# Beginning every SBUF buffer at a multiple of 64 bytes in a kernel of windowed attention and routed experts

### Which function is being tuned?

```python
x = L0_attn_x
xn = _layernorm(x, axis=-1)
x = x + attention(xn, wq, bq, wk, bk, wv, bv, wo, bo, qn_w, kn_w) + ffn(xn, Wr, W1, W2)

# attention: rms-normed q and k, masked scores, then
masked_attn = where(invalid, 0, softmax(scores))
denom = mean(sigmoid(masked_attn), -1) + 0.5
fitness = 1.0 / (denom * sum(1.0 / denom, axis=2))
attn = softmax(scores + log(fitness)[..., None])
out = (attn @ v) @ wo + bo

# ffn: 8 experts, top 2
topk_vals, topk_idx = top_k(xf @ Wr.T, 2)
w = softmax(topk_vals)
sort_idx = argsort(topk_idx.reshape(-1)); rev = sort_idx // 2
chunks = xf[rev].reshape(8, S // 8, 256)          # equal chunks, S = 16384
eo = (gelu(chunks @ W1) @ W2).reshape(S, 256)
out = zeros.at[rev].add(eo * w_sorted[:, None])
```

### What does the change do?

Behind every tensor whose size per partition leaves 1 to 32 bytes over a multiple of 64, an unused tensor of 32 bytes per partition is taken. Sizes that leave such a rest: `scratch` (16,416 bytes), `minus_half`, `odd_i`, `owner`, `warm`, `stats`, `mv`, `places` and `toks`. No instruction is added or taken away.

```diff
@@ -50,6 +51,7 @@
     NG = NT // G4
     LN_EPS, RMS_EPS = 1e-5, 1.1920928955078125e-07
     NEG = -1.0e30
+    LINE = 64
 
@@ -63,7 +65,11 @@
     with ctx:
         def sb(name, shape, dt=F32):
-            return ctx.enter_context(nc.sbuf_tensor(name, shape, dt))
+            tensor = ctx.enter_context(nc.sbuf_tensor(name, shape, dt))
+            size = prod(shape[1:]) * (2 if dt == BF16 else 4)
+            if 0 < size % LINE <= LINE // 2:
+                ctx.enter_context(nc.sbuf_tensor(name + "_gap", [P, LINE // 8], F32))
+            return tensor
```

More of the change, by code:

```diff
@@ L3 @@
 from contextlib import ExitStack
+from math import prod
 P = 128
```

### Where does the old version spend its time?

The page is one execution under the profiler, slowest core; times in us unless marked ns, Lnnn a source line. Parts: engine busy times, 40 slices in busy tenths (PEclk is TensorE's granted clock), DMA queues, the critical chain, the costliest instruction groups (busy, mean ns, idle before and its releaser), DMA issues.

```text
span 1447.4 us, 42805 instructions
## 1 busy us (share of the span) xinstructions
PE 1303.7 (90%) x15407; PEld 1219.0 (84%) x15408; DVE 1092.0 (75%) x1950; ACT 1039.5 (72%) x3316; POOL 959.3 (66%) x925
## 2 busy tenths in 40 slices
PE   5757999999999999999999999999999999999900
PEld 5736999899998999898989999899989998999800
DVE  7696777877777777877777777777787777777688
ACT  4655777878787787877787788787777778777700
POOL 6306777777777777776777777777777777777500
PEclk8968999999999999999999999999999999999955
DMA  9601112110121112111120112111111112011099
GB/s 302 237 0 55 38 36 65 59 36 29 33 94 33 33 36 65 54 36 35 60 65 29 33 36 86 37 36 36 59 61 36 33 62 66 30 34 36 27 339 361
DMA packets 68557, 102.67 MB, mean 71 GB/s; under 512 B 7592, under 2 KB 50096, under 8 KB 68528
## 3 DMA queue, kind: packets, MB, share of 16 engines
q1 hardware_dynamic: 47536, 60.33, 12.5%
q0 software_dynamic: 12288, 33.57, 7.4%
q10 hardware_dynamic: 8704, 8.39, 1.7%
HBM read 68.71 MB, written 33.55 MB: 71 GB/s over the span
## 4 chain that ended last, share of the span: by engine, by line
PE 74%; DVE 8%; issue 7%; DMA 4%; ACT 3%; POOL 3%; SPq 1%; DVEq 0%; POOLq 0%; ACTq 0%
PE hidden_ps L1067 23%; PE ffn_ps L1119 18%; PE attn_ps L967 12%; PE scores_ps L1105 4%; PE scores_ps L1147 4%; PE scores_ps L1126 3%; DMA out_dram<-raw 3%; ACT scratch L565 3%; PE scores_ps L1059 2%; PE scores_ps L1134 2%; PE hidden_ps L1053 2%; DVE scratch L787 1%; PE ffn_ps L1010 1%; POOL xy L420 1%; PE hidden_ps L996 1%
## 5 line engine op out<-in xcount | busy, mean ns | idle before, releaser
L565 ACT ACTIVATE scratch<-scores_ps,nmax 128x64 f32<-128x64 f32 x1024 | 303.7, 350 | 75.4 <-DVE nmax L840 75.4
L400 POOL TENSOR_TENSOR rms<-rms,minus_half 128x32 f32<-128x32 f32 x64 | 349.4, 5459 | 5.3
L1067 PE MATMUL hidden_ps<-gTh,w1h 128*128 128x256 f32 x1024 | 309.8, 303 | 1.5 <-issue 1.5
L1119 PE MATMUL ffn_ps<-w2h,hh 128*128 128x256 f32 x1024 | 289.0, 282 | 0.0
L1067 PE MATMUL hidden_ps<-gTl,w1h 128*128 128x256 f32 x1024 | 287.1, 280 | 0.0
L1067 PE MATMUL hidden_ps<-gTh,w1l 128*128 128x256 f32 x1024 | 286.8, 280 | 0.0
L1119 PE MATMUL ffn_ps<-w2h,hl 128*128 128x256 f32 x1024 | 283.2, 277 | 0.0
L1119 PE MATMUL ffn_ps<-w2l,hh 128*128 128x256 f32 x1024 | 283.1, 277 | 0.0
L565 ACT ACTIVATION_READ_ACCUMULATOR scratch<-scores_ps,nmax 128x1 f32 x1024 | 250.2, 244 | 0.0
L1067 PEld LDWEIGHTS hidden_ps<-gTh,w1h 128*128 128x128 f32 x1024 | 193.6, 189 | 14.3 <-issue 14.3
L760 DVE TENSOR_TENSOR hl<-hf,hh 128x512 fp32r<-128x512 f32 x256 | 181.1, 707 | 17.7 <-ACT hh L542 17.7
(11 more groups left out here) (182 smaller groups left out, 2997.6 us busy)
## 6 DMA issues: line engine op xcount, KB each, us to landing
raw<-in_L_ffn_W_dram SPq DMA_DIRECT2D x32, 512.0 KB, 4.0
xn_all<-in_L_attn_x_dram SPq DMA_DIRECT2D x16, 512.0 KB, 8.8
normed_rows<-xn_all SPq DMA_DIRECT2D x16, 512.0 KB, 6.4
xres<-in_L_attn_x_dram SPq DMA_DIRECT2D x64, 128.0 KB, 2.0
side<-expert_rows SPq DMA_DIRECT2D x16, 512.0 KB, 5.6
out_dram<-raw ACTq DMA_DIRECT2D x32, 256.0 KB, 6.0
hf<-expert_rows SPq DMA_DIRECT2D x8, 512.0 KB, 5.7
xy<-expert_rows SPq DMA_DIRECT2D x8, 512.0 KB, 5.7
```

The source lines that it names most:

```text
L400: step(nc.gpsimd.tensor_tensor(rms[:, :], rms[:, :], minus_half[:, :].to_broadcast([P, 2 * H]), ALU.pow), base)
L565: ex = nc.scalar.activation(e_sb[:, jj * DC + ag % DC, ag // DC, :], S[:, jj, ag * P:ag * P + WIN], ACT.Exp, bias=nmax[:, u:u + 1], accum_ ...
L1067: return MM(HB[:, q % 2, (f % 2) * UNIT:(f % 2 + 1) * UNIT], (w1h, w1l, w1h)[k][:, c, f * P:(f + 1) * P], (gTh, gTh, gTl)[k][:, c, :], sta ...
L1119: last = MM(FM[:, n * D:(n + 1) * D], h[:, c, rows], w[:, c, :], start=(c == 0 and k == 0), stop=(c == FCH - 1 and k == 2))
```

### How long did it take before?

| | |
|---|---|
| time, median of 3 runs | 1452.94 us |
| lowest and highest | 1449.91, 1454.57 us |
| the profiled execution | 1449.2 us, its span 1447.4 us |
| TensorE busy (matmul, weight load) | 90%, 84% |
| VectorE, ScalarE, GpSimd busy | 75%, 72%, 66% |
| DMA | 102.67 MB, mean 71 GB/s |
| chain that ended last | PE 74%, DVE 8%, issue 7%, DMA 4%, ACT 3%, POOL 3% |

### What did the forecast say?

The prediction took TensorE to bound the steady stretch and transfers the ends. From 1452.9 us it took off about 1 us, with the gaps themselves costing no instruction, and predicted 1452.0 us, range 1446.5 to 1456.5.

### What happened to the run time?

The kernel now needs 0.69% more time.

The changed kernel takes 1462.74 us (median of 4 runs, 1462.54 to 1464.49) against 1453.18 us (4 runs, 1449.91 to 1454.57): ratio 1.0069, 95% interval 1.0051 to 1.0086. It is slower by 9.6 us; 1452.0 us had been predicted, in a range of 1446.5 to 1456.5. Both programs have the same 42,805 instructions. The two executions that were profiled lie further apart than the medians: their spans are 1447.4 us before and 1461.1 us after. Of these 13.7 us, 3.0 lie ahead of the first product with w2h, which begins at 132.6 and 135.6 us.

The account below looks back on a forecast made before the run.

Parts of the forecast that it names:

- TensorE is the bound in the steady stretch.: Steady middle stretch: TensorE sets the time, busy 1118.80 of 1140 us at full clock.
- I see nothing for alignment to give back there: 0 us.: TensorE's matmuls and weight loads in the steady stretch: shifted operands already run at full rate, so 0 us gain.
- Which tensors began shifted: Buffers: raw, matmul weights, and from rlw on aTh to hh began 32 bytes past 64; xn_all, scratch, xs to at did not.
- The other engines have slack: Steady stretch: GpSimd's addition into xres could save perhaps 0.2 us a tile off the path; faster GpSimd might return 1-2 us.
- The ends, bound by transfers: First 40 us at 310 GB/s, mostly aligned, and last 77 us at 331 GB/s, shifted: 0 to 2 us gain.
- The way to slower that was named: GpSimd's copy to xs ends 0.1 us later in 64 tiles, TensorE waits: 6 us, 1459 us; slower by over 0.3%: 0.06.

### Why was the prediction wrong?

The cause of the outcome: the gaps moved hh and hl, the operands loaded as weights in the second expert product, 128 bytes further away from w2h and w2l, the operands that stream past them. At the new distance 48 products per turn go on at 118 ns instead of 113, 5.66 us in place of 5.47. One piece of the first expert product, 12 products with w1h and w1l, became 0.04 us shorter, and that gained nothing: TensorE reached its next wait, for aTl from VectorE, earlier and left it at the same time. The median from a turn's first product to its last goes from 19.11 to 19.29 us over the 55 ordinary turns, and from the first turn to the 63rd the trace has 10.5 us more, against 9.6 us between the measured medians, 1453.18 and 1462.74 us. The cause is shown by moving hh and hl (with the small tensors behind them) by 128 bytes in the old layout, alignment untouched: 1460.93 us. With w2h and all behind it moved as well, so that the distance is the old one again, the kernel took 1450.23 us. Alignment to 64 as such costs nothing: with the gap behind scratch alone, which aligns the same four operands and keeps their distance, it took 1451.00 us. The kernel before, timed beside these, took 1452.78 us next to the first two and 1453.35 us next to the last.

Step by step:

- "TensorE is the bound in the steady stretch." Right, and it is why so small a slowing of one kind of product is seen nearly in full: the 63 runs of 48 took 10.9 us more from first product to last, and the stretch that holds them 10.5 us.
- "I see nothing for alignment to give back there: 0 us." The step that failed. It was drawn from products whose operands both lay 32 past a multiple of 64 and ran at 114 ns, and from weight loads of 188 and 189 ns from shifted and aligned buffers. That judged each operand by itself, and by itself it holds: the loads from xTh, aTh, w1h, w1l, hh and hl take 187 to 191 ns after the change too. But the rate of these 48 products hangs on a pair, and 114 ns was taken for a rate that the layout could only better. The change lengthened every distance that spans minus_half, odd_i, owner or warm, and those distances were not worked out, though the sizes gave them: four gaps of 32 bytes between w2h and hh, that is 128. The term was 0 where it measured 10.5 us.
- Which tensors began shifted: right for all that the argument used. Of xs to at, said to be aligned, owner did begin 32 past a multiple of 64; nothing here turns on it.
- The other engines have slack: right. GpSimd's addition into xres, all of whose operands became aligned, went from 834 to 833 ns, so there was no gain from alignment in it either. TensorE does not wait for it at all: VectorE reads xres, and waits there for TensorE's attn_ps in all 64 turns, 82.1 us before and 81.9 after. TensorE's wait for xs went from 13.6 to 14.1 us in all.
- The ends, bound by transfers, with 0 to 2 us of gain: nothing came. The last 77 us move 331 GB/s with shifted and with aligned buffers, the first 40 us 310 before and 307 GB/s after.
- The way to slower that was named, with a chance of 0.06 for all that is slower by over 0.3%: two engines' reads collide, the copy to xs ends late, and this costs 6 us. Its size is near by luck, its mechanism is not what happened: TensorE's wait for xs grew by 0.5 us, and its wait for aTl by 1.7 us, which only swallowed the gain of the shorter 12 products. The two operands that count are both TensorE's own.

The rows of the changed kernel that bear on these steps are, first the addition into xres and the weight loads, by form (busy us, mean ns):

```profile
L460 POOL TENSOR_TENSOR xres<-xres,bo_b 128x256 f32<-128x256 f32 x64 | 53.3, 833 | 0.0
...
L973 PEld LDWEIGHTS attn_ps<-wqkvl,xTh 128*128 128x128 f32 x256 | 48.7, 190 | 6.0
...
L973 PEld LDWEIGHTS attn_ps<-wol,aTh 128*128 128x128 f32 x128 | 24.1, 188 | 0.0
```

And TensorE's wait for xs (us in total, times, longest):

```profile
PE ffn_ps L1016 <- POOL xs L397: 14.1, 9, 1.7
```

What stays open is the mechanism below the distance. That the reading of the next weights and the streaming of the moving operand get in each other's way in SBUF is a guess that fits the runs of 48 in all layouts, but no run looks inside it. Nor is it settled what settles a single run: three of the changed kernel's 63 runs of 48 were fast at the bad distance, among them the turn at 1244 us, in the same code and at the same addresses as its neighbours. In the first expert product the 12 products behind the transposes of scratch kept the slow rate in 41 of 55 turns before and in 47 after, at two distances whose remainders by 256 are 192 and 64, so for short runs the distance is not enough.

### What carries over to other kernels?

When a layout in SBUF changes, work out for each hot matmul how far its weights lie from its moving operand, not only how each is aligned; here 128 bytes more between them slowed the kernel by 0.5 to 0.7%, in four layouts, and 256 bytes did nothing. This was seen for an unbroken run of 48 matmuls; the short runs of this kernel follow it in part or not at all. When a change that touches no instruction costs time and the waits of the bound engine explain little of it, count the matmuls in a fixed stretch and compare the intervals between their starts: the mean duration of one (277 against 279 ns) hides what the interval (113.3 against 117.8 ns) shows. A pad in front of one operand is a cheap experiment, and it goes both ways. And a piece of work that became shorter on the bound engine gains nothing where that engine waits right behind it: here 0.04 us a turn went into the wait for aTl.

### What was not expected of the hardware?

The stream of weight load and matmul pairs here has two stable rates at full clock, 113.3 and 117.8 ns for 256 columns; a run of 48 that has settled on one, within its first six products or so, stays there to its end. Which one it is follows the address of the weights less that of the moving operand, modulo 256: 64 gives the fast rate and 192 the slow one, in 243 and in 245 of 252 runs of 48 products each. In the first expert product this holds in part: of the runs of 12 behind the products of scratch and v, 217 of 220 were fast at 64 and 175 of 220 slow at 192, but of those behind the transposes of scratch only 70 of 220 were fast at 64.

The Trainium skill, "SBUF — State Buffer", section "Who interferes with whom", gives TensorE two read ports, one for the moving operand and one for the weight load, as independent, and has it that PE never waits on anyone. From that one would expect no cost of where the two operands lie to each other. The runs here differ: moving hh and hl by 128 bytes took the kernel from 1452.78 us to 1460.93 us. The measurement decides, though no run shows that it is the two reads that meet.

The Trainium skill, "TensorE: Matmul & The Clock Gate", section "Back-to-back issue gap", says that in a stream of such pairs the spacing is set by both operations together. The trace agrees in so far as the spacing hung on where the loaded and the streamed operand lie to each other; with the same weight loads of 187 to 188 ns and the same 256 columns it had two values.
